# A graph kernel's weighted sums as 64x64x64 products in four quarters of the array

## The edit

The first half's sums become 48 products of 64x64x64: per chunk `c`, tile `t`, graph `b` of the tile and half `f` of the chunk's features. The graph picks the rows of the array, the feature half its columns. Graph 0 and graph 1 of a tile write to two different banks, so a chunk takes two banks and the three chunks six. Chunk 0 lies in the bank of the relevance and the first of `col_ps`, chunk 1 in the other two of `col_ps`, chunk 2 in two banks of `row_ps`. TensorE therefore waits for the second half's z before chunk 2, for the first ReLU before the relevance, and for all three before y tiles 2 and 3. The ReLU reads both banks of a chunk and puts its columns back in order. On GpSimd the bias adds of tiles 0 and 1 move ahead of the wait for the first softmax. The second half's sums stay as they were.

```diff
-        att_ps = ps("att_ps", [P, TILES, P])
-        col_ps = ps("col_ps", [P, KC, TOK])
+        front_ps = ps("front_ps", [P, 1 + KC, TOK])
+        att_ps = front_ps[:, 0, :].rearrange("p (t n) -> p t n", n=P)
+        col_ps = front_ps[:, 1:1 + KC, :]
         row_ps = ps("row_ps", [P, TILES, 512])
...
+        first_h_ps = (front_ps[:, 0:2, 0:TOK // 2], front_ps[:, 2:4, 0:TOK // 2], row_ps[:, 2:4, 0:TOK // 2])
...
+            pool.wait_ge(xn_in[0], 16)
+            bias_tile(0, 0)
+            bias_tile(0, 1)
             pool.wait_ge(attn_ready, 2)
-            for g in range(GROUPS):
+            bias_tile(0, 2)
+            bias_tile(0, 3)
+            for g in range(1, GROUPS):
...
-                    nc.scalar.activation(h_sb[:, c, :], col_ps[:, c, :], ACT.Relu,
-                                         bias=gcn_b_sb[:, c:c + 1]).then_inc(relu_done, 1)
+                    if g == 0:
+                        nc.scalar.activation(h_sb[:, c, :].rearrange("p (t b n) -> p b t n", b=2, n=NODES),
+                                             first_h_ps[c].rearrange("p b (t n) -> p b t n", n=NODES), ACT.Relu,
+                                             bias=gcn_b_sb[:, c:c + 1]).then_inc(relu_done, 1)
...
+            def first_h_part():
+
+                pe.wait_ge(first_attnT_ready, 2 * (NODES // SQUARE) ** 2)
+                pe.wait_ge(y_ready, TILES)
+                for c in range(KC):
+                    if c == KC - 1:
+                        pe.wait_ge(z_ready, 2 * KC)
+                    for t in range(TILES):
+                        for b in range(2):
+                            r = slice(b * NODES, (b + 1) * NODES)
+                            for f in range(2):
+                                o = slice(c * P + f * NODES, c * P + (f + 1) * NODES)
+                                mm = nc.tensor.matmul(
+                                    first_h_ps[c][f * NODES:(f + 1) * NODES, b, t * NODES:(t + 1) * NODES],
+                                    y_sb[0][r, t, o], attnT[r, t * P + b * NODES:t * P + (b + 1) * NODES],
+                                    start=True, stop=True)
+                    mm.then_inc(h_done, 1)
...
-            h_part(0)
+            first_h_part()
+            pe.wait_ge(relu_done, 1)
             rel_part(1)
+            pe.wait_ge(relu_done, KC)
             y_tile(1, 2)
```

More of the change, by code:

```diff
@@ L166, in adj_resnorm_kernel @@
         z_ps = (col_ps, row_ps[:, 1:TILES, :])
-        c1_row_ps = att_ps[:].rearrange("p t n -> p (t n)")[:, 0:HID]
+        c1_row_ps = front_ps[:, 0, 0:HID]
+        first_h_ps = (front_ps[:, 0:2, 0:TOK // 2], front_ps[:, 2:4, 0:TOK // 2], row_ps[:, 2:4, 0:TOK // 2])
         c12_sum_ps = row_ps[:, 0, YW:YW + KC]
@@ L457, in attnT_part @@
                 act.wait_ge(h_done, KC * g)
-                nc.scalar.activation(attnT[:], att_ps[:].rearrange("p t n -> p (t n)"),
+                nc.scalar.activation(attnT[:], front_ps[:, 0, :],
                                      ACT.Identity).then_inc(attnT_ready, 1)
@@ L466, in relu_part @@
                         act.wait_ge(h_lo_ready, KC * (g - 1) + c + 1)
-                    nc.scalar.activation(h_sb[:, c, :], col_ps[:, c, :], ACT.Relu,
-                                         bias=gcn_b_sb[:, c:c + 1]).then_inc(relu_done, 1)
+                    if g == 0:
+                        nc.scalar.activation(h_sb[:, c, :].rearrange("p (t b n) -> p b t n", b=2, n=NODES),
+                                             first_h_ps[c].rearrange("p b (t n) -> p b t n", n=NODES), ACT.Relu,
+                                             bias=gcn_b_sb[:, c:c + 1]).then_inc(relu_done, 1)
+                    else:
+                        nc.scalar.activation(h_sb[:, c, :], col_ps[:, c, :], ACT.Relu,
+                                             bias=gcn_b_sb[:, c:c + 1]).then_inc(relu_done, 1)
                 act.wait_ge(relu_done, KC * (g + 1))
@@ L1045, in h_chunk, with last_h_part @@
                 return mm
[L1047 to L1051, removed]
+            def first_h_part():
[14 more added lines that the diff above has]
+                    mm.then_inc(h_done, 1)
+            def last_h_part(g):
+                pe.wait_ge(attnT_ready, g)
                 pe.wait_ge(y_ready, TILES * (g + 1))
                 for c in range(KC):
-                    if g >= 1:
-                        pe.wait_ge(relu_done, KC * (g - 1) + c + 1)
+                    pe.wait_ge(relu_done, KC * (g - 1) + c + 1)
                     h_chunk(g, c).then_inc(h_done, 1)
@@ L1133, in _ @@
             out_tile(0, TILES - 1)
-            h_part(1)
+            last_h_part(1)
             out_by_chunk(1, (0, 1))
```

## The program it belongs to

```python
# per graph: x is 64 x 384, adj is 64 x 64 with ones on the diagonal
dep_emb = dep_emb_table[adj]
hi = x[:, None] @ W1_w[:384] + dep_emb @ W1_w[384:] + W1_b
hj = x[None, :] @ W2_w[:384] + dep_emb @ W2_w[384:] + W2_b
relevance = sum(hi * hj, axis=-1)                 # 64 x 64
A = softmax(where(adj != 0, relevance, -1e9), axis=1)
h = relu((A @ x) @ gcn_w + gcn_b)                 # weighted sums
out = layernorm(x + h @ Wo_w + Wo_b)
```

## Baseline

| | |
|---|---|
| time, median of 3 runs | 67.4 us (67.03 to 67.76) |
| time of the profiled execution | 67.47 us |
| its span, slowest core | 65.7 us (64.6 to 65.7 over the cores) |
| TensorE matmuls busy | 59.6 us, 91% |
| VectorE busy | 42.5 us, 65% |
| ScalarE busy | 33.0 us, 50% |
| GpSimd busy | 27.7 us, 42% |
| mean granted TensorE clock, slowest core | 0.991 |
| weighted sums (L1043), both halves | 48 passes, 5.7 us |
| chain that ended last | TensorE 72%, DMA 11%, VectorE 10% |

### One profiled run, no edit

One profiled execution on the slowest core, in us unless ns is written; L12 is line 12 of the kernel. 1 busy time (PEld: TensorE's weight loads), 2 busy tenths in 40 slices (PEclk: granted clock), 3 DMA queues, 4 the chain that ended last, 5 costly groups with the idle time before them and its releaser, 6 DMA issues.

```text
span 65.7 us, 1196 instructions; the slowest of 8 cores (64.6 to 65.7 us)
## 1 busy us (share of the span) xinstructions
PE 59.6 (91%) x412; PEld 55.4 (84%) x412; DVE 42.5 (65%) x126; ACT 33.0 (50%) x70; POOL 27.7 (42%) x37
## 2 busy tenths in 40 slices
PE   3999979999999999999999999999999999999200
PEld 3999937999998778898889999999999999999100
DVE  1014339889998910048189319995979999699960
ACT  0551215349039981740844368333496288978300
POOL 5408016579109999000019999900000679103000
PEclk9999999999999999999999999999999999999996
DMA  0697899999999976000000000000000020090634
GB/s 0 139 264 181 227 291 285 339 365 345 304 333 320 275 180 264 34 0 5 0 10 0 5 0 0 0 0 0 0 0 10 0 103 17 19 335 6 231 112 156
DMA packets 4534, 8.46 MB, mean 129 GB/s; under 512 B 621, under 2 KB 3502, under 8 KB 4526
## 3 DMA queue, kind: packets, MB, share of 16 engines
q1 hardware_dynamic: 4016, 7.83, 38.3%
q10 hardware_dynamic: 510, 0.53, 2.9%
HBM read 6.79 MB, written 1.57 MB: 127 GB/s over the span
## 4 chain that ended last, share of the span: by engine, by line
PE 72%; DMA 11%; DVE 10%; SPq 1%; issue 1%; DVEq 0%
DMA w2T_sb<-in_w21T_dram 11%; PE row_ps L925 10%; PE row_ps L927 10%; PE row_ps L926 10%; PE col_ps L1043 8%; PE att_ps L1030 5%; PE row_ps L946 4%; PE col_ps L927 3%; PE row_ps L950 3%; PE row_ps L955 3%; PE col_ps L926 3%; PE col_ps L925 3%; DVE stats L780 2%; DVE res L775 2%; DVE normed L812 1%; PE row_ps L1078 1%
## 5 line engine op out<-in xcount | busy, mean ns | idle before, releaser
L378 POOL TENSOR_TENSOR xb<-xb,wo_b_sb 128x384 f32<-128x384 f32 x8 | 8.4, 1092 | 8.0 <-DVE attn L652 8.0
L421 ACT ACTIVATE y_sb<-row_ps 128x386 f32<-128x386 f32 x8 | 3.6, 491 | 5.1 <-PE row_ps L927 5.1
L387 POOL TENSOR_TENSOR rstd<-var_eps,minus_half 128x1 f32<-128x1 f32 x4 | 2.3, 572 | 8.9 <-DVE var_eps L749 8.9
L1043 PE MATMUL col_ps<-attnT,y_sb 128*128 128x128 f32 x48 | 5.7, 275 | 0.0
L1043 PEld LDWEIGHTS col_ps<-attnT,y_sb 128*128 128x128 f32 x48 | 5.6, 192 | 0.0
L932 PE MATMUL col_ps<-ones 128*128 128x128 f32 x20 | 4.6, 429 | 1.0 <-DVE ones L555 1.0
L562 DVE CAST w2T_hi<-w2T_sb 128x386 fp32r<-128x386 f32 (+1 forms) x3 | 1.7, 570 | 5.8 <-DMA w2T_sb<-in_w21T_dram 5.7
L932 PEld LDWEIGHTS col_ps<-ones 128*128 128x128 f32 x20 | 4.3, 331 | 1.0 <-DVE ones L555 1.0
L370 POOL TENSOR_TENSOR xT_lo<-xT_sb,xT_hi 128x512 fp32r<-128x512 f32 x3 | 3.8, 1307 | 3.1 <-ACT xT_hi L435 3.1
L361 POOL TENSOR_TENSOR w2T_lo<-w2T_sb,w2T_hi 128x384 fp32r<-128x384 f32 (+1 forms) x2 | 2.6, 1314 | 5.8 <-DVE w2T_hi L562 5.8
L706 DVE TENSOR_TENSOR h_lo<-h_sb,h_hi 128x512 fp32r<-128x512 f32 x6 | 4.8, 808 | 0.3
(11 more groups left out here) (146 smaller groups left out, 166.9 us busy)
## 6 DMA issues: line engine op xcount, KB each, us to landing
xb<-in_xn_dram SPq DMA_DIRECT2D x2, 768.0 KB, 14.5
out_dram<-normed SPq DMA_DIRECT2D x7, 192.0 KB, 1.9
xT_sb<-in_xT_dram SPq DMA_DIRECT2D x3, 256.0 KB, 8.5
xT_sb<-in_xT_dram SPq DMA_DIRECT2D x1, 768.0 KB, 11.0
w1T_sb<-in_w21T_dram SPq DMA_DIRECT2D x3, 192.0 KB, 5.2
gcn_sb<-in_gcn_w_dram SPq DMA_DIRECT2D x3, 192.0 KB, 8.3
normed<-in_w2n_dram SPq DMA_DIRECT2D x1, 576.0 KB, 9.2
wo_sb<-in_wo_w_dram SPq DMA_DIRECT2D x1, 576.0 KB, 12.5
```

The lines of the kernel that those rows point to most:

```text
L378: nc.gpsimd.tensor_tensor(xb[g][:, t, :], xb[g][:, t, :], wo_b_sb[:], ALU.add).then_inc(xb_ready, 1)
L421: nc.scalar.activation(y_sb[g][:, t, :], row_ps[:, t, 0:YW], ACT.Identity).then_inc(y_ready, 1)
L1043: mm = nc.tensor.matmul(col_ps[:, c, o], y_sb[g][:, t, c * P:(c + 1) * P], attnT[:, o], start=True, stop=True)
```

## Measured

Run time went down by 1.2%.

The changed kernel is faster: over 21 runs of each, the ratio to the kernel before is 0.9876, with a 95% interval of 0.9844 to 0.9909. Of the 67.45 us that the kernel before took in those runs, that is 0.84 us (67.45 x 0.0124; 0.61 to 1.05 us by the interval), or about 66.6 us.

The account below looks back on a forecast made before the run. The prediction took TensorE to bound the kernel, gapless from the first half's sums to the last output product. With 1.0 us saved on the sums and nothing taking it back, 67.4 - 1.0 = 66.4 us, range 65.8 to 67.7 us.

Parts of the forecast that it names:

- The cost of a pass: First half's sums on TensorE: four quarters at once make a pass 16 to 19 ns, saving 1.0 us.
- The removed zeros: First half's sums: twelve 128x128x128 products become 48 of 64x64x64, so 96 passes of half the columns, 56 ns each alone.
- The 5.4 us divided by quarters: First half's sums: 96 passes at 56 ns, 5.4 us in all, divided by how many quarters truly work together.
- The switch of the array's cut: TensorE: switching the way in which the array is cut costs about 0.1 us.
- The new waits: Relevance waits for the first ReLU, forecast from 38.05 to 38.75, before the sums end at about 39.1; no gain lost.
- The bias adds: Two of GpSimd's eight move ahead; VectorE's last h_lo starts earlier, meets fewer; output products begin at 44.1 instead of 45.13.
- The strongest way to the other side: First half's sums: 32 ns per pass whatever runs beside it, 3.1 us in all, 67.9 us total; within 1%: 0.30.

## Afterwards

### Why the prediction was right, and which of its terms were off

**The main cause.** The kernel is faster because the first half's sums take 1.56 us on TensorE instead of 2.68, on every core, and TensorE passes that on without a gap to the first output product (6.49 us from the start of the sums instead of 7.61). Two things together do it. A pass covers 64 features instead of 128, which lets passes follow every 58 to 59 ns instead of every 112 (a recorded weight load of 64 features is 53 ns shorter, which points to the load as what keeps the distance); and four neighbours in four quarters of the array start within 20 ns of each other. Twenty-four passes before are twenty-four groups of four after. Take away the feature split, and the sums take 2.82 us; keep it but order the products so that neighbours share their rows, or their columns, and they take 2.08 us, in 33 groups.

**The cost of a pass.** The prediction took 56 ns for a pass alone, saw two column halves overlap 1.7 fold in the relevance products, and assumed that a split by rows brings as much again: 16 to 19 ns, 1.5 to 1.8 us, 1.0 us saved. Measured were 16.3 ns and 1.12 us saved. The sum comes out, but its picture of the factors has to be corrected: they do not fall short of 2 because quarters disturb each other. A group takes 58 to 59 ns whether it has two members or four, against 112 ns for a full pass, so a pair runs 1.9 fold. The 1.7 fold came from the ends of the relevance products: the second group starts 49 ns late (a distance of 100 ns, where 51 is usual), and the first pass behind them starts 152 ns after their last one. The sums have such ends too: 24 groups at 58 to 59 ns are 1.40 us of the 1.56. The 56 ns for a pass alone was half of 112 ns; no run has such a pass alone.

**The removed zeros.** The prediction counted 96 passes of half the columns over the quarters, which makes columns streamed the price. The run with the split by graph alone removed the same zeros and took 2.82 us. It is the features of a pass that had to be halved; halving the columns without that bought nothing. The 5.4 us divided by quarters came near the truth only because this change halves the features as well as the columns.

**The switch of the array's cut** was put at 0.1 us, without a number behind it. The traces have about that: the first pass of the sums starts 271 ns after the last y pass instead of 181, and the second group comes 49 ns late (87 instead of 38). Both lie inside the 1.56 us. The forecast named this term without adding it: 2.68 less 1.5 to 1.8 us is already 0.9 to 1.2 us, with 1.0 in the middle. The 1.12 us lie in that range, near its upper end.

**The new waits cost nothing,** as predicted. The first ReLU was forecast at 38.05, 0.53 us after the sums begin; it begins 0.69 us after them and lasts 0.69 us, and the relevance starts 1.55 us after them. The relevance follows the sums with no gap on any core.

**The bias adds.** The prediction said that VectorE's last h_lo would meet less of them, and that nothing would take the gain back. Both are right for the change as it is, up to the output products, but the reason was thinner than it read. With the adds put back behind the softmax, the y tiles end 6.49 us after the start of the sums and h_lo is done at 6.51 us, and with the first weights then still to be loaded TensorE gives back 0.38 us. Moved without the new sums they gave nothing.

**The strongest way to the other side** was a price of 32 ns a pass whatever runs beside it, 3.1 us in all. It did not come, because that price belonged to a pair in two column halves, not to a pass: the same 58 to 59 ns, divided by four, is 15.

**The total.** Predicted were 66.4 us; by the ratio it is about 66.6, and 66.8 with the six runs of 67.15 to 67.24 us counted as well. On the mean of the cores the time from the sums to VectorE's last operation shrank from 26.02 to 24.90 us, by the whole 1.12 us. Behind it, where the last stores land, 2.29 us became 2.55, so 0.86 us are left up to the end. These 0.26 us were a term that the prediction did not have. The last packet of the stores ends 1.71 us after VectorE instead of 1.46, and what follows takes 0.8 us in both. What slows the stores is open. The single cores scatter more than the means differ (2.14 to 2.57 us before, 2.15 to 3.10 after), but the mean was 2.53 to 2.69 us in all four kernels with 96 passes of sums, and 2.29 to 2.36 us in the three with 24 or 48. The former also load one more packet of instructions per core, as the queue rows of core 7 show, before and after:

```profile
q8 instruction: 4, 0.07, 0.5%
```

```profile
q8 instruction: 5, 0.08, 0.5%
```

That the longer program is the cause is only a guess; no run tested it. The additional packet itself is loaded at 38.8 to 41.9 us in the kernel after, over 22 us before VectorE's last operation, so it can't be what holds up the stores directly. Two executions of one kernel can differ in their tails as well.

### What to carry to other kernels

A small product is priced by the group: look at the distance between starts, see which of the two keeps it, the weight columns (here the features) or the streamed columns, and see how many quarters of the array start together. Removing zeros paid here only where the number that keeps the distance went down with it (2.82 us without that, 1.56 with it, 2.68 before), and in full only where the order put four different quarters next to each other (2.08 us where it did not). When TensorE gets faster, look at who was just in time before: here VectorE had 0.88 us in hand, not enough for 1.12 us, and a side job of GpSimd had to move.

### What the runs showed of the hardware

With 64 rows, 64 features and 64 columns a pass, column halves and row halves of the array pair equally well: the sums took 2.08 us with either kind as neighbours, and 1.56 us with all four quarters in turn. Passes start 6 to 8 ns apart within a group of the changed kernel (2 to 8 ns in the other two orders), and weight loads of different quarters, those in different columns of the same rows too, start just as close. The Trainium skill, in "TensorEngine Tiling (Array Packing)", section "Key Properties", says that different tiles can run weight loads and products in parallel; the traces agree. In "TensorE: Matmul & The Clock Gate", section "The mechanism", it says that weight loads overlap with running products only where the rows differ, and that products start in program order. The traces differ in both: the relevance products use all 128 rows and pair at 7 ns, weight loads and products alike, and with all products of one graph ahead of the other's, passes of a later chunk started ahead of those of an earlier one. Here the measurement decides.

VectorE's h_lo, with two operands from SBUF, takes 1.38 us when it starts during one of GpSimd's adds and 0.69 us when none is running. The Trainium skill, in "SBUF — State Buffer", section "SBUF: two separate sides", tells of a port pair that the two engines lock for a whole operation, for operations of VectorE with two SBUF inputs (against one of GpSimd that reads SBUF) among others; the doubled time agrees with it.
